# Output product in six bfloat16 terms, full units of maxima and value products in quarters: an attention and MLP layer on one core

### What is the reference?

```python
B, S, D, H, DH, HID = 4, 2048, 256, 16, 16, 1024
xn = layernorm(x)                                   # over D
Q, K, V = (xn @ W + b for W, b in ...)              # (B, H, S, DH)
A = softmax(where(causal, Q @ K.T / 4, -1e5))
Z = A @ V
attn = einsum('bhsd,de->bse', Z, WO) + H * bO       # WO (16, 256): one output matrix for all heads
m1, m2 = ...                                        # per batch, rank 4, from 16 of its tokens
h = gelu(xn @ W1.T + scale * (xn @ m1) + b1)        # 1024 hidden
ffn = h @ W2.T + scale * (h @ m2.T) + b2
return x + attn + ffn
```

### What does the change do?

The output product's operands are split into three bfloat16 parts each, stacked on 6 x 18 = 108 rows, and multiplied in one pass; GpSimd does the splits. Units of maxima are packed so that each is as full as 1,024 columns allow. Value products go in quarters (128 queries) instead of halves. Some waits at the start of `attend` move, and in `front` the order of norm, transposes and statistics.

```diff
+OUT_TERMS = [(0, 0), (0, 1), (0, 2), (1, 0), (1, 1), (2, 0)]
+ROWS = DH + 2
+OUT_ROWS = len(OUT_TERMS) * ROWS
+ALIKE = [sum(a == part for a, _ in OUT_TERMS) for part in range(PARTS)]
-def row_maxima():
...
+def full_units(t0, t1):
+    pieces = [(h, t, k0, min(MW, (t + 1) * P - k0), slot)
+              for t in range(t0, t1) for h in range(GH) for slot, k0 in enumerate(range(0, (t + 1) * P, MW))]
+    units = []
+    for piece in sorted(pieces, key=lambda piece: -piece[3]):
+        for unit in units:
+            used = sum(other[3] for other in unit)
+            if used + piece[3] <= MW:
+                unit.append(piece + (used,))
+                break
+        else:
+            units.append([piece + (0,)])
+    return units
+NA = len(full_units(*SETS[0]))
+MAXIMA = full_units(*SETS[0]) + full_units(*SETS[1])
-LEAD = 12
+LEAD = 10
-PIECES = 2
+PIECES = 4
...
-            self.pe = start + {"z": 0.46, "sum": 0.25, "out": 0.86}[job[0]]
+            self.pe = start + {"z": 0.46, "sum": 0.25, "out": 0.23}[job[0]]
...
+    def parts(self, m):
+        self.order.append(("parts", m))
+        self.pool = max(self.pool, self.pe) + 2.0
+        self.rest.append((("sum", m), self.pool))
...
-        for k1 in range(0, keys, CH):
-            w = min(CH, keys - k1)
+        cuts = [0] + [k1 for k1 in range(1, keys) if (at + k1) % CH == 0] + [keys]
+        for k1, k2 in zip(cuts, cuts[1:]):
+            w = k2 - k1
...
-UNITS_IN = [[2] * HT + [4] * TT, [2] * HT + [NA - 48, 0, 0, 0]]
+UNITS_IN = [[1] * HT + [4] * TT, [2, 1] * (HT // 2) + [NA - 36, 0, 0, 0]]
 # front: POOL norm(m + 1) after the first part of high(m); ACT root(m + 1) inside out(m), high_turned(m + 1) after it,
 # turned(m + LAG) inside gelu(m), table(ACT.Exp) at the end; PE turn(m + 1) at the end of projections(m);
 # DVE statistics(m + 2) and inverse(m + 1) inside split(m), low_turned(m + 1) after it (for m >= 1)
...
+                def sum_in_parts(m):    # GpSimd: z = the 16 sums, H and 1, as three bfloat16 parts
+                    nc.gpsimd.tensor_scalar(block(0), z.unsqueeze(2).broadcast_to([P, TT, ALIKE[0], ROWS]), 1.0, 0.0, ALU.mult, ALU.add).then_inc(p_step, 1)
+                    nc.gpsimd.tensor_tensor(zl[:], z, zp[:, :, 0:ROWS], ALU.subtract).then_inc(p_step, 1)
+                    nc.gpsimd.tensor_scalar(block(1), zl[:].unsqueeze(2).broadcast_to([P, TT, ALIKE[1], ROWS]), 1.0, 0.0, ALU.mult, ALU.add).then_inc(p_step, 1)
+                    nc.gpsimd.tensor_tensor(zp[:, :, ends[2]:ends[3]], zl[:], zp[:, :, ends[1]:ends[1] + ROWS], ALU.subtract).then_inc(p_step, 1)
...
-                nc.gpsimd.memset(wo[:], 0.0).then_inc(wo_cleared, 1)
+                nc.gpsimd.tensor_scalar(identb[:], ident[:], 1.0, 0.0, ALU.mult, ALU.add).then_inc(ident_cast, 1)
...
-                    nc.scalar.activation(zT[:], sc[i % 3][:, 0:P], ACT.Copy).then_inc(sc_done, 1)
+                    nc.scalar.activation(zT[0:OUT_ROWS], sc[i % 3][0:OUT_ROWS], ACT.Copy).then_inc(sc_done, 1)
...
                 def turn_sum(m):
                     for t in range(TT):
-                        ins = pe.matmul(to[COLS * t:COLS * (t + 1), 0:P], zs[b % 2][:, TT * c + t], ident[:], start=True, stop=True)
+                        for r in range(0, OUT_ROWS, COLS):
+                            r1 = min(r + COLS, OUT_ROWS)
+                            ins = pe.matmul(to[r:r1, t * P:(t + 1) * P], zp[:, t, r:r1], identb[:], start=True, stop=True)
                 def heads_out(m, half):
-                            ins = pe.matmul(to[r:r + COLS, D * t:D * (t + 1)], zT[:, r:r + COLS], wo[:, 2 * half + t], start=True, stop=True)
+                            at = (2 * half + t) * P + r
+                            ins = pe.matmul(to[r:r + COLS, D * t:D * (t + 1)], zT[0:OUT_ROWS, at:at + COLS], wo[0:OUT_ROWS], start=True, stop=True)
...
-                pe.wait_ge(pv_cleared, 1)     # at the start of PE's attend; now at its first value product
-                pe.wait_ge(zs_set, 4)         # now on POOL
```

More of the change, by code:

```diff
@@ L61 @@
 SLOTS = 2
-def row_maxima():
[L67 to L86, removed]
 CUT = TT * (CB - 1)
 SETS = [(0, CUT), (CUT, KT)]
+def full_units(t0, t1):
[13 more added lines that the diff above has]
+MAXIMA = full_units(*SETS[0]) + full_units(*SETS[1])
+NM = len(MAXIMA)
 def maximum_at(h, t):
@@ L94, in maximum_at @@
     return GH * t0 + (t1 - t0) * h + t - t0
-NA = sum(pieces[0][1] < CUT for pieces in MAXIMA)
-LEAD = 12
+LEAD = 10
 PASSES = 4
-PIECES = 2
+PIECES = 4
 PRS = 3
@@ L107 @@
 SUM_STEP = 5
+WO_SPLIT = ("S", 1, 4, 0)
+WO_PLACE = ("S", 1, 8, 0)
 QKD = 16 * 2 * len(TERMS)
@@ L245, in lay @@
             if n >= QB and s == SUM_STEP and h == 0:
-                self.rest.append((("sum", n - QB), 0.0))
+                self.parts(n - QB)
         elif name == "V":
@@ L285, in lay @@
                 if job[1] == QUADS - 1:
-                    self.rest.append((("sum", CB * (B - 1) + job[2]), self.pool))
+                    self.parts(CB * (B - 1) + job[2])
                 return
-            self.pe = start + {"z": 0.46, "sum": 0.25, "out": 0.86}[job[0]]
+            self.pe = start + {"z": 0.46, "sum": 0.25, "out": 0.23}[job[0]]
             begin = max(self.act, self.pe + self.LATE)
-            self.act = begin + {"z": 0.3, "sum": 0.16, "out": 0.49}[job[0]]
+            self.act = begin + {"z": 0.3, "sum": 0.49, "out": 0.49}[job[0]]
             self.bank.append(self.act + 0.11)
@@ L600, in high @@
                         nc.gpsimd.tensor_scalar(parts[:, k, 0], qk32[:, k], 1.0, 0.0, ALU.mult, ALU.add).then_inc(hi_ready, 1)
+                        if k == 0 and 2 <= m + 1 < NCH:
+                            norm(m + 1)
                 norm(0)
+                norm(1)
                 for i in SLOTS_ALL:
-                    if i + 1 < NCH:
-                        norm(i + 1)
                     if i < NCH and i % CB == 0:
@@ L660, in out @@
                             high_own(m // CB)
[L661 to L664, removed]
+                        if k == 2 and m == 0:
+                            high_turned(1)
+                        if k == 4 and m == 0:
+                            turned(1)
                         if k < 4:
@@ L671, in out @@
                                                  scale=0.25 if k < 2 else 1.0).then_inc(qk_out, 1)
+                        if k == 0 and 2 <= m + 1 < NCH:
+                            root(m + 1)
                         if k > 0:
@@ L681, in gelu @@
                         nc.scalar.activation(g[:, k], psH[k % 2][:], ACT.Gelu, bias=b1c[:, k:k + 1]).then_inc(g_ready, 1)
+                        if k == 1 and m + LAG < NCH:
+                            turned(m + LAG)
                 act.wait_ge(set_up, 3)
@@ L695, in _ @@
                         out(i)
-                    if i + 2 < NCH:
-                        root(i + 2)
+                    if 2 <= i + 1 < NCH:
+                        high_turned(i + 1)
                     if 0 <= i + 1 - LAG < NCH:
                         table(ACT.Gelu)
+                table(ACT.Exp)
             @block.tensor
@@ L728, in projections @@
                     for k in range(4):
-                        if k == 2 and m + 1 < NCH:
-                            turn(m + 1)
+                        if k == 2 and m == 0:
+                            turn(1)
                         if 4 * m + k >= 2:
@@ L747, in projections @@
                             ins.then_inc(v_ready, 1)
+                    if 2 <= m + 1 < NCH:
+                        turn(m + 1)
                 def first_maxima(i, place):
@@ L831, in split @@
                             low_own(m // CB)
-                        if k == 2 and m + 1 < NCH:
-                            low_turned(m + 1)
+                        if k == 2 and m == 0:
+                            low_turned(1)
+                        if k == 3 and m + 2 < NCH:
+                            statistics(m + 2)
                         if k < 4:
@@ L839, in split @@
                             nc.vector.tensor_tensor(qk32[:, k], qk32[:, k], parts[:, k, 0], ALU.subtract).then_inc(rest_ready, 1)
+                        if k == 0 and 2 <= m + 1 < NCH:
+                            inverse(m + 1)
                         if k > 0:
@@ L940, in _ @@
                         split(i)
+                    if 2 <= i + 1 < NCH:
+                        low_turned(i + 1)
                     if i < NCH and i % CB == 0:
                         own_hidden(i // CB)
-                    if i + 2 < NCH:
-                        statistics(i + 2)
-                        inverse(i + 2)
                     if 0 <= i - LAG:
@@ L973, in attend @@
         zs = [sb(f"zs{v}", [P, KT, COLS]) for v in range(2)]
-        zT = sb("zT", [P, P])
-        wo = sb("wo", [P, TT, D])
+        zp = sb("zp", [P, TT, OUT_ROWS], BF16)
+        zl = sb("zl", [P, TT, ROWS])
+        zT = sb("zT", [P, CH], BF16)
+        identb = sb("identb", [P, P], BF16)
```

(69 more changed lines are left out.)

### What does the profiler show before the change?

The page is one execution under the profiler, slowest core; times in us unless marked ns, Lnnn a source line. Parts: engine busy times, 40 slices in busy tenths (PEclk is TensorE's granted clock), DMA queues, the critical chain, the costliest instruction groups (busy, mean ns, idle before and its releaser), DMA issues.

```text
span 2169.0 us, 81434 instructions
## 1 busy us (share of the span) xinstructions
PE 2105.2 (97%) x35837; PEld 1351.1 (62%) x35837; DVE 1631.1 (75%) x3245; ACT 1578.1 (73%) x3122; POOL 482.8 (22%) x1073
## 2 busy tenths in 40 slices
PE   5999999999889999999999999999999999999997
PEld 4888888888554455565555556555555655555553
DVE  6335243442667999999999999999999999999940
ACT  4445354442137788888888889888898988889897
POOL 3111110110011122131322313132231312313142
PEclk9999999999999999999999999999999999999999
DMA  7434484323143112122222212222222222221010
GB/s 208 149 125 137 133 166 155 110 79 105 34 72 69 39 37 47 39 45 57 52 54 52 64 38 67 53 52 53 52 64 43 62 55 50 53 52 44 24 61 21
DMA packets 99938, 155.87 MB, mean 72 GB/s; under 512 B 13176, under 2 KB 79936, under 8 KB 99584
## 3 DMA queue, kind: packets, MB, share of 16 engines
q1 hardware_dynamic: 98768, 149.88, 26.7%
q10 hardware_dynamic: 816, 0.79, 0.1%
HBM read 98.78 MB, written 51.71 MB: 69 GB/s over the span
## 4 chain that ended last, share of the span: by engine, by line
PE 66%; ACT 3%; issue 1%; POOL 0%; DVE 0%; POOLq 0%
PE sc L1219 22%; PE pv L1247 21%; PE ring L316 20%; ACT pr L1158 3%; PE sc L1266 2%; PE sc L1284 1%; PE sc L1256 0%; ACT zt L1165 0%; PE sc L1275 0%; DVE ring L329 0%; DVE mx L327 0%; POOL yo L1132 0%; POOL pr L1092 0%; POOLq L1010 0%; POOL wo L1134 0%
## 5 line engine op out<-in xcount | busy, mean ns | idle before, releaser
L1158 ACT ACTIVATE pr<-sc 128x512 f32<-128x512 f32 (+3 forms) x2560 | 1259.6, 536 | 183.9 <-PE sc L1219 142.4
L329 DVE CUSTOM_DVE_ANT_0 ring<-ring,mask 128x640 f32<-128x640 f32 (+2 forms) x976 | 866.3, 911 | 86.3 <-PE ring L316 71.7
L1219 PE MATMUL sc<-qs,ks 99*32 99x512 bf16 (+3 forms) x10240 | 875.5, 350 | 11.4 <-issue 7.1
L316 PE MATMUL ring<-ks,qs 96*32 96x512 bf16 (+3 forms) x10576 | 718.1, 337 | 6.1 <-POOL zs L1140 3.9
L1247 PE MATMUL pv<-pr,vq 128*17 128x256 f32 (+1 forms) x9216 | 684.5, 367 | 0.7 <-POOL pr L1092 0.4
L327 DVE TENSOR_REDUCE mx<-ring 128x1 f32<-128x768 f32 (+3 forms) x496 | 476.3, 960 | 25.6 <-PE ring L316 16.8
L1219 PEld LDWEIGHTS sc<-qs,ks 99*32 99x32 bf16 x10240 | 295.3, 95 | 270.7 <-ACT pr L1158 52.6
L316 PEld LDWEIGHTS ring<-ks,qs 96*32 96x32 bf16 x10576 | 294.3, 97 | 215.7 <-DVE mx L329 25.7
L1092 POOL TENSOR_SCALAR_AFFINE_SELECT pr<-pr 128x256 f32<-128x256 f32 x512 | 205.9, 406 | 893.8 <-ACT pr L1158 892.7
L1247 PEld LDWEIGHTS pv<-pr,vq 128*17 128x17 f32 x9216 | 265.6, 98 | 136.5 <-issue 3.2
L681 ACT ACTIVATE g<-psH,b1c 128x512 f32<-128x512 f32 x128 | 88.1, 689 | 245.0 <-PE psH L720 245.0
(11 more groups left out here) (95 smaller groups left out, 1404.9 us busy)
## 6 DMA issues: line engine op xcount, KB each, us to landing
qk_scr<-parts SPq DMA_DIRECT2D x64, 384.0 KB, 3.1
qs<-qk_scr SPq DMA_DIRECT2D x96, 256.0 KB, 4.1
ks<-qk_scr SPq DMA_DIRECT2D x96, 256.0 KB, 4.0
v_scr<-vp SPq DMA_DIRECT2D x64, 136.0 KB, 2.7
vq<-v_scr SPq DMA_DIRECT2D x16, 544.0 KB, 3.7
x_in<-in_x SPq DMA_DIRECT2D x16, 512.0 KB, 7.2
y<-in_x SPq DMA_DIRECT2D x16, 512.0 KB, 4.7
y_scr<-y SPq DMA_DIRECT2D x16, 512.0 KB, 3.0
```

Source lines behind the costliest of these rows:

```text
L316: ins = pe.matmul(pair[r:r + COLS, at + k1:at + k1 + w], q[0:KROWS, h, t * P + r:t * P + r + COLS], k[0:KROWS, h, k0 + k1:k0 + k1 + w], st ...
L329: ins = nc.vector.tensor_tensor_reduce(out=piece, in0=piece, in1=mask[:, MW - keys:MW], scale=1.0, scalar=NEG, op0=ALU.add, op1=ALU.max, a ...
L1158: nc.scalar.activation(pr[h // 2][probs(n, s)][:, h % 2, q0:], sc[i % 3][:, q0:], ACT.Exp).then_inc(sc_done, 1)
L1219: ins = pe.matmul(to[r:r + COLS, q0:], k[:, h, j * P + r:j * P + r + COLS], q[:, h, c * CH + q0:(c + 1) * CH], start=True, stop=True)
```

### How fast was the old version?

| what | before |
| --- | --- |
| time, median of 3 runs | 2170.49 us (2169.52 to 2171.24) |
| time of the profiled execution | 2170.77 us |
| its span in the trace | 2169.0 us |
| TensorE products busy | 2105.2 us (97%), 35837 instructions |
| TensorE weight loads busy | 1351.1 us (62%) |
| VectorE busy | 1631.1 us (75%), 3245 instructions |
| ScalarE busy | 1578.1 us (73%), 3122 instructions |
| GpSimd busy | 482.8 us (22%), 1073 instructions |
| mean granted TensorE clock | 0.991 of full speed |

### Did it help?

The edit saved 0.7% of the run time.

| what | before | after |
| --- | --- | --- |
| time, median | 2170.86 us | 2155.52 us (2154.83 to 2156.0) |
| ratio | | 0.993, 95% interval 0.9913 to 0.9947 |
| time of the profiled execution | 2170.77 us | 2156.0 us |
| span in the trace | 2169.0 us | 2153.9 us |
| TensorE products busy | 2105.2 us | 2089.2 us (97%), 43261 instructions |

The change saves 15.3 us; 26 had been forecast. First, the groups of TensorE by shape after the change, in the columns of the earlier trace rows: the output is now 256 records of bfloat16, and the value products are 17408 of 128 columns.

What follows compares the result with a forecast made beforehand. TensorE, busy 398.98 of 400 us in the middle of the attention stage, was taken as the bound; -21 + 5 - 5 - 3 - 3 + 1 = -26 gave about 2144 us, range 2126 to 2160.

Steps and rivals of the forecast that it cites:

- The output's size: Output product, 32 jobs on TensorE: bfloat16 form holds it about 0.22 us a job instead of 0.88; 21 us saved.
- Quarters: Value products in the attention stage: about 1,000 extra products at equal columns, 5 ns each; +5 us.
- fuller units at the front's end: From 560 to 600 us, where TensorE and VectorE alternate: fewer handshakes, same columns and elements; -5 us.
- TensorE's wait on the zeroed sums: TensorE's 3.9 us wait goes off its start, but 640 to 660 us also waits on landing data; -3 us.
- the reordered front: Front: reordering can save only at its first slots; -3 us.
- a wait for landing data: From 640 to 660 us: said to wait also on landing data, in setting the zeroed sums' saving at -3 us.
- The strongest way to a slower time: Extra value products cost 30 ns each, 31 us, and GpSimd's split delays masks: about 2176 us; slower given 0.07.
- GpSimd's four steps: At the end, four GpSimd steps are added before the last output; +1 us.

### Why was the prediction right in its direction, and too large?

**What made the kernel faster: the output product.** It was forecast to hold TensorE 0.22 instead of 0.88 us a job, and does: a job took 0.86 us before, and the two jobs of a chunk take 0.43 us now. With the output product alone in the kernel before, the time fell from 2171.4 to 2155.3 us, by 16.1 us; the whole change reached 2155.5. So the output is the main cause, and beside it all the other parts sum to about nothing. The parts do not add up, though: with the output put back to float32 and the rest of the change kept, the kernel took 2163.8 us. The rest saves 7.6 us without the new output and nothing that can be told with it.

**How 26 us became 15.3.** Of the 10.7 us that are missing, 4.9 are the output's, forecast to save 21 and worth 16.1 by itself. The other 5.8 are those of the other parts, forecast to save 5 together and worth nothing that can be told beside the output.

**The output's size.** 21 us were forecast, from 32 jobs at a TensorE that bounds the kernel. It bounds it in the eleven quads in the middle, each with one chunk (two jobs), where the output alone saved 1.15 us a quad (94.36 to 93.21), 12.6 us in all; 1.32 a quad had been forecast. The last five chunks fall into the last quad, where no maxima are left; that quad and the end became only 2.7 us shorter, where the forecast has 6.6 for five chunks. These are the windows from 2110 to 2140 us, in the kernel before and in the changed one (us, then the busy us of TensorE, its weight loads, VectorE, ScalarE and GpSimd):

```profile
2110.00:2140.00 30.00, 27.52 (x508) 12.08 (x504) 0.25 (x1) 28.80 (x63) 7.51 (x15) 1.00 0.16 55
...
2110.00:2140.00 30.00, 28.00 (x751) 17.86 (x740) 0.25 (x1) 28.93 (x65) 8.72 (x18) 1.00 0.06 21
```

ScalarE is busier there than TensorE, and in the chain of work that ended last its exponentials take 36% of the stretch from 2100 to 2153 us before and 56% after, against 1.8% from 1000 to 1400 us before. The step that failed carried a bound read in the middle, 398.98 of 400 us, to the end, where TensorE is not the only limit.

**Quarters, forecast +5 us from 5 ns for each of about 1,000 extra products.** The pace was right: 0.22 us for 128 columns. Where both kernels have full units, and the gaps between TensorE's starts are taken off, a middle quad costs 0.37 us more for its 64 extra products, 6 ns each; where both have the units of before, 0.77 us, 12 ns each. But the price hangs on the units: with the units of before put back in the changed kernel it took 2173.3 us, 18 more than the output alone (the front's new order lies in that difference too), and with halves put back, so that full units stand without quarters, 2156.6. The step that failed is the one that priced the two parts by themselves; they change the order in which the forecast lays the work, and each alone makes a middle quad longer (95.0 with quarters and 94.0 with full units, against 93.2 with neither), both together 93.1. The prediction did not foresee that the two need each other; that its +5 and -5 come to about nothing together is luck. Why one part alone disturbs the order was not tried.

**The front and the units in it, forecast -5, -3 and -3 us** (fuller units at the front's end, TensorE's wait on the zeroed sums, the reordered front). From 560 to 600 us TensorE's busy time did not rise (34.74 to 33.85 us), and with the units of before put back in the changed kernel the first exponential came at 623.7 us, with the full ones at 625.5: the 5 us did not show there. The wait of 3.9 us on the zeroed sums went, but a wait of 1.6 us on TensorE's own sequencer came in its place. The front and the start of the attention stage together came 4.7 us earlier (first exponential at 625.5 against 630.2), and quad 0 gave 5.2 us back (120.5 against 115.3).

**Where they were given back.** Quad 0's idle time from 640 to 660 us was taken for a wait for landing data. It is a wait for instructions. In the kernel before, TensorE stood 7.1 us; in the changed one 4.2 and 7.4, for nothing that the profile shows, each time until 1.6 to 1.9 us behind an instruction packet, while bulk loads of 256 KB kept the DMA engines over 90% busy almost throughout. It is the place in TensorE's own stream that counts: in all eight kernels traced such a wait comes after exactly 6,731 products and weight loads, whatever work stands there, and in the changed kernel the one ahead of it comes 256 earlier, as many as a packet of 16,384 bytes holds at 64 bytes each. With the loads of quad 0 spread and nothing else changed, the kernel took 2144.9 us instead of 2155.5, and the output alone 2146.8 instead of 2155.3. So late instructions cost both kernels, and only the difference, about 2 us, falls on the parts beside the output. The quarters make quad 0 long: with halves put back it took 111.7 us instead of 120.5, with 6.9 us of these waits instead of 11.6 (one execution of each). Spreading the loads does not level it: the changed kernel's quad 0 is then 113.3 us and that of the output alone 107.8. What else lies in this difference was not tried, nor were the loads spread in the kernel before.

The Trainium skill, page "Runtime: NRT & Kernel Launch", section "Instruction fetch mechanics", says that instructions come in blocks of 16 KiB by a DMA queue of the engine's own, and that the cost of crossing a block is mostly hidden. The trace agrees with the size (339 packets, 5.55 MB, 16.4 KB each). It agrees with the second half in the middle, where TensorE is busy 399.87 of 400 us over 85 packets, but not in quad 0, where two crossings cost TensorE 11.6 us.

**What the forecast of the way back missed.** The strongest way to a slower time was 30 ns for each extra value product, 31 us in all, and GpSimd's split delaying the masks, with 2176 us. (In place of the 5 us already in the sum, 31 us give about 2170; the masks had no number of their own.) The masks are not delayed: TensorE waits 0.4 us for them in all. An extra price of quarters of 18 us did show, with the units of before only. At the end, GpSimd's four steps were forecast at +1 us: TensorE waits 5.8 us for the sums' parts where it waited 2.9 for the sums.

**Open.** The changed kernel is slower by 0.9 us a quad in quads 11 to 14 than in quads 4 to 10 (94.01 against 93.09 us). Of the seven longest gaps between TensorE's starts from 820 to 2056 us (0.37 to 0.88 us), six end 1.4 to 1.6 us behind an instruction packet. With the loads of quad 0 spread it stays (94.15), with the output in float32, at about as many instructions, it is not there (94.49 against 94.45). Why these quads alone have it was not tried.

### What carries over to other kernels?

Cost a product by the starts of its neighbours in the timeline, and count only the jobs in stretches where its engine is the last to finish; a tail with another limit returns little. Where TensorE has a wait that the profile puts down to nothing ("issue") in a stretch with full DMA engines (share 0.86 to 1.00 here), look at whether it ends just behind an instruction packet; if so, spreading the loads is worth trying, here 8 to 11 us for two lines. Parts that feed one order of work should be tried in pairs and not priced alone: quarters cost 18 us with the units of before and nothing with full ones.

### What did the runs show of the hardware that was not expected?

TensorE can run out of instructions while bulk loads fill the DMA engines. In the bunch of loads the packets of 16 KB started 14 us apart (637.9 and 652.2 us) where the changed kernel takes one every 5 us in the middle, and each of the two waits, of 4.2 and 7.4 us, ran into a stretch at half clock, granted from 639.6 to 646.4 and from 653.2 to 660.0 us: the window from 640 to 660 us shows 0.67. The timeline of the changed kernel behind the first wait shows the price at the lower of the two levels, 1.2 GHz: a value product of 128 columns takes 0.43 us from start to start (643.41 to 643.84), against 0.22 at 2.4 GHz.

```profile
641.27 1.13 PE L1336 MATMUL sc<-ident,zt 128*32 128x68 f32 x32 [4.22 <-issue]
...
643.41 0.70 PE L1317 MATMUL pv<-pr,vq 128*17 128x128 f32 x8
...
643.84 0.70 PE L1287 MATMUL sc<-qs,ks 99*32 99x512 bf16 x4
```
